# A four-layer decoder on one core: delta-rule convolutions on TensorE, state-space steps regrouped, causal masks in 32-row tiles, bias rows in bf16

### What does this kernel compute?

```python
# layer 0, mixer (delta rule), shortened
q = silu(dw_causal_conv(x @ Wq, conv_q_w))      # 4 taps a channel, k and v likewise
beta = sigmoid(x @ Wb)
delta_out = delta_rule_chunkwise(q4, k4, v4, beta)      # chunks of 32 tokens, 4 heads of 32
local_out = dw_causal_conv(vflat, local_w)      # 7 taps
mid_out = dw_causal_conv(vflat, mid_w)          # 25 taps
# 14 features a head (mean, variance, cross products of the four outputs)
# -> router MLP -> softmax -> mixture -> two RMS norms -> Wo

# layer 3, mixer (state space), 256 channels in 4 heads, 16 states a channel
dA = exp(d_t[..., None] * A)
s = s * dA + (d_t * u_t)[..., None] * B_t[:, :, None, :]
y_t = einsum('bhdn,bhn->bhd', s, C_t)

# layers 1 and 2, attention of 16 heads of 8, causal
scores = where(causal, scores, -inf)
```

### Which lines change?

The short convolutions are folded into the projections (four weight matrices for q, k and v, each scaled by a tap, on shifted inputs). The local and middle taps become products of 32 x 32 diagonal tiles. A state-space step holds 8 channels x 16 states on the partitions. The causal mask is added in four tiles of 32 rows, with the columns that are masked or kept. Bias rows become three bf16 rows. The strings of turns are placed anew: 1,199 warm products for two rounds, 1,213 for the last two; TensorE's pieces of a stream go from 830 to 754 for two rounds, VectorE's from 588 to 540. The context's preparation moves from the start of L0_cross into L0_delta.

```diff
@@ delta, TensorE
-for name, w in (("p0", "d_Wq"), ("p1", "d_Wk"), ("p2", "d_Wv"), ("beta", "d_Wb_wide")):
-    P.close(pe.matmul(t, W[w][:], hT[:], start=True, stop=True), f"{nm}.{name}")
+def project(n):
+    t = P.open(pe, f"{nm}.{n}")
+    for tp in range(CONV_K):
+        last = pe.matmul(row_tiles(t), tap_W[n][:, tp, :], hT_pad[:, :, tp:tp + L], start=tp == 0, ...)
+def taps(i):
+    for c in range(4):
+        kind, n = share_of[c][i]
+        at, diag, o = (0, local_diag, PAD - LOCAL_K + 1 + n) if kind == "local" else (1, mid_diag, n)
+        for r in range(4):
+            bank = P.bank(f"{nm}.cv{r}")
+            ins = pe.matmul(row_tiles(bank[quads[c], at * N:(at + 1) * N]), diag[quads[r], n, :],
+                            vpad[quads[r], :, o:o + L], ...)
...
+t = P.open(pe, nm + ".both", width=2 * N)
+for r in range(4):
+    last = pe.matmul(t[quads[r], :], W["blocks"][:, 5, :], parts[:, r, :], start=True, stop=True, ...)
@@ delta, ScalarE
+for r in range(4):
+    t = P.take(act, f"{nm}.cv{r}")
+    P.give(act.copy(parts[:, r, :], t), f"{nm}.cv{r}")
@@ delta, VectorE
-ins = dve.scalar_tensor_tensor(out=dst, in0=src, scalar=w[:, k:k + 1], in1=dst, op0=ALU.mult, op1=ALU.add)
...
@@ state space, TensorE
-for m in (1, 2):
-    t = P.open(pe, f"{nm}.bc{m}.{c}.{n}", width=2 * N)
-    for j in range(2):
-        last = pe.matmul(t[:, j * N:(j + 1) * N], sel_state[:, n + j, :], parts[0:96, m - 1, c, :], ...)
+names = [f"{nm}.{x}.{c}.{k}.{half}" for half in range(2) for x in ("d", "u")]
+t = [P.open(pe, n, width=2 * N) for n in names]
+for turn in range(2):
+    for a in range(4):
+        x = (a + turn) % 2
+        src = delta if x == 0 else du
+        ins = pe.matmul(t[2 * (a // 2) + x][:, a % 2 * N:(a % 2 + 1) * N],
+                        W["sel_channel"][quads[a], k, :], src[quads[a], c, :], ...)
...
-for j in range(2):
-    last = pe.matmul(total[:, c * N:(c + 1) * N], ident[:], yc[:, k % RING, j, :], ...)
+for a in range(4):
+    last = pe.matmul(total[quads[a], c * N:(c + 1) * N], W["sel_sum"][:, k, :], yc[:, a // 2, a % 2, :], ...)
@@ state space, ScalarE
-    ins = act.activation(decay[:, k % RING, j, :], dstart[:, c, :], ACT.Exp, scale=ssm_A[:, c, n + j:n + j + 1])
+    ins = act.activation(decay[:, n % RING, j, :], t[:, j * N:(j + 1) * N], ACT.Exp, scale=ssm_A[:, g:g + 1])
@@ attention, TensorE
-last = pe.matmul(v, ident_bf[:], spread((causal_T_bf if turned else causal_bf)[:], NI), ...)
+r = slice(32 * j, 32 * j + 32)
+for c in range(4):
+    part, cols = slice(32 * c, 32 * c + 32), slice(0, 32 * c + 32) if turned else slice(32 * c, L)
+    last = pe.matmul(v[part, :, cols], ident32_bf[r, :],
+                     spread((causal_T_bf if turned else causal_bf)[r, c, cols], NI), ...)
@@ bias rows, TensorE
-pe.matmul(t[:, 0:G * w].rearrange("p (s f) -> p s f", s=G), ones_row[:], spread(row, G), ...)
+pe.matmul(row_tiles(t), ones_row_bf[:], spread(bias_bf[:, k * D:(k + 1) * D], G), ...)
```

More of the change, by code:

```diff
@@ L181, in host_constants @@
     c["blocks"] = np.stack(lev + [i32 == j32], 1).astype(np.float32)
-    c["causal"] = np.where(i >= j, 0.0, -1e9).astype(np.float32)
-    c["causal_T"] = np.where(i <= j, 0.0, -1e9).astype(np.float32)
+    q32 = (p % 32)[:, None, None] + 32 * np.arange(4)[None, :, None]
+    c["causal"] = np.where(q32 >= np.arange(L), 0.0, -1e9).astype(np.float32).reshape(128, 4 * L)
+    c["causal_T"] = np.where(q32 <= np.arange(L), 0.0, -1e9).astype(np.float32).reshape(128, 4 * L)
     c["before_T"] = (i < j).astype(np.float32)
     c["head_of"] = (i // DELTA_D == np.arange(DELTA_H)[None, :]).astype(np.float32)
+    scale = [1.0 / (DELTA_D - 1) if f < 8 and f % 2 else 1.0 / DELTA_D for f in FEATURES]
+    c["feature_scale"] = np.repeat(np.array(scale, np.float32), DELTA_H)[:, None]
     c["token"] = (p[:, None] + L * np.arange(STREAMS * G)[None, :]).astype(np.float32)
@@ L609, in late_setup_dve @@
             dve.tensor_scalar(ident_root[:], ident[:], MASK_ROOT, None, ALU.mult)
-            dve.tensor_copy(causal_bf[:], W["causal"][:])
-            dve.tensor_copy(causal_T_bf[:], W["causal_T"][:])
+            for dst, name in ((causal_bf, "causal"), (causal_T_bf, "causal_T")):
+                dve.tensor_copy(dst[:].rearrange("p c k -> p (c k)"), W[name])
+            dve.tensor_copy(ident32_bf[:], W["blocks"][:, 5, :])
+            left = W["bias_rows"]
+            q.link(dve.tensor_copy(bias_bf[:], left))
+            for k in range(2):
+                q.link(dve.tensor_tensor(left, left, bias_bf[:] if k == 0 else bias_parts[0], ALU.subtract))
+                q.link(dve.tensor_copy(bias_parts[k], left))
+            q.link(dve.tensor_scalar(bias_bf[:], bias_bf[:], ident[0:3, 0:1], None, ALU.mult))
+            for k in range(2):
+                q.link(dve.scalar_tensor_tensor(out=bias_bf[:], in0=bias_parts[k], scalar=ident[0:3, k + 1:k + 2],
+                                                in1=bias_bf[:], op0=ALU.mult, op1=ALU.add))
             for n in ("Wq", "Wq_swap", "Wk", "Wk_swap", "Wv"):
@@ L717, in residual_dve, with bias_row @@
                         P.wait_given(dve, name)
-                    def bias_row(pe, t, row, start=True):
-                        w = row.shape[-1]
-                        pe.matmul(t[:, 0:G * w].rearrange("p (s f) -> p s f", s=G), ones_row[:],
-                                  spread(row, G), start=start, stop=False, skip_group_check=True)
-                    work = spare if part == "first" else scratch
+                    def bias_row(pe, t, name):
+                        k = BIASES.index(name)
+                        pe.matmul(row_tiles(t), ones_row_bf[:], spread(bias_bf[:, k * D:(k + 1) * D], G), start=True,
+                                  stop=False, skip_group_check=True)
+                    work = spare if part == "first" else scratch[:, CTX_PLACE:CTX_PLACE + 2 * N]
                     def ctx_pe(pe):
@@ L1189, in up @@
                                     w = W[wb if kind else wa]
-                                    P.close(pe.matmul(t[0:rows, :], w[:, r0:r0 + rows], hT[:], start=True, stop=True),
+                                    P.close(pe.matmul(row_tiles(t[0:rows, :]), w[:, r0:r0 + rows], hT, start=True, stop=True),
                                             f"{nm}.u{k}{n}")
@@ L1690, in add_up @@
-                            def add_up(k):
-                                c, n = steps[k]
-                                if n == 0:
+                                t = [P.open(pe, f"{nm}.wide{2 * c + h}", width=2 * N) for h in range(2)]
+                                for m in range(2):
+                                    for h in range(2):
+                                        r = slice(64 * h, 64 * h + 64)
+                                        w = W["s_rep"][r, (2 * c + m) * 128:(2 * c + m + 1) * 128]
+                                        ins = pe.matmul(t[h][:, m * N:(m + 1) * N], w, xc[r, c, :], start=True, stop=True,
+                                                        skip_group_check=True)
+                                        if m == 1:
+                                            P.close(ins, f"{nm}.wide{2 * c + h}")
@@ new lines, in pe_f @@
+                            yield from widened(0)
+                            yield
+                            P.wait_given(pe, nm + ".dtr")
+                            t = [P.open(pe, f"{nm}.dt{c}") for c in range(2)]
+                            for c in range(2):
+                                P.close(pe.matmul(t[c], W["s_dt"][quads[c], :], dtr[quads[c], :], start=True, stop=True,
+                                                  skip_group_check=True), f"{nm}.dt{c}")
+                            yield from widened(1)
@@ L1814, in dve_f @@
                             yield
-                            for n, (k, c) in enumerate(pairs):
-                                yield
-                                dve.wait_ge(ev(nm + ".high"), n + 1 + before(nm + ".high"))
-                                t = P.take(dve, f"{nm}.rows{k}{c}")
-                                P.give(dve.tensor_tensor(rest[0:96, k, c, :], t[0:96, :], parts[0:96, k, c, :], ALU.subtract),
-                                       f"{nm}.rows{k}{c}")
-                            yield
@@ new lines, in driven @@
+                            def driven(n):
+                                c, k, half = steps[n]
+                                h = 2 * c + half
+                                if n < 2 or n in (8, 9):
+                                    P.wait_given(dve, f"{nm}.wide{h}")
+                                t = P.take(dve, f"{nm}.u.{c}.{k}.{half}").rearrange("p (j t) -> p j t", j=2)
+                                P.give(dve.tensor_tensor(inp[:, n % RING], t, spread(wide[:, h, 0, :], 2), ALU.mult),
+                                       f"{nm}.u.{c}.{k}.{half}")
@@ new lines, in dve_f @@
+                            yield
+                            driven(0)
```

(163 more changed lines are left out.)

667 lines of the change are left out of this document (314 added, 353 removed).

### What did one profiled run look like?

The page is one execution under the profiler, slowest core; times in us unless marked ns, Lnnn a source line. Parts: engine busy times, 40 slices in busy tenths (PEclk is TensorE's granted clock), DMA queues, the critical chain, the costliest instruction groups (busy, mean ns, idle before and its releaser), DMA issues. The chain is left out here.

```text
span 4099.9 us, 100990 instructions
## 1 busy us (share of the span) xinstructions
PE 3809.7 (93%) x41447; PEld 2740.3 (67%) x41447; DVE 3002.7 (73%) x7740; ACT 1911.3 (47%) x4424; POOL 640.6 (16%) x924
## 2 busy tenths in 40 slices
PE   4899989999999989999989998999999999999987
PEld 3576666676666676676767666676766667666765
DVE  5668777686877868778776877868787687876762
ACT  2355444545336453464435644355543645335441
POOL 2110212111120121202111020210212012120003
PEclk6899989999999989999899998999999999999998
DMA  3300000000000000000000000000000000000012
GB/s 96 80 2 1 10 1 10 1 5 6 5 7 1 9 2 9 2 2 9 2 10 2 1 10 1 10 2 1 10 1 10 1 9 2 7 2 1 4 37 69
DMA packets 52824, 46.00 MB, mean 11 GB/s; under 512 B 8354, under 2 KB 48914, under 8 KB 52126
## 3 DMA queue, kind: packets, MB, share of 16 engines
q1 hardware_dynamic: 48076, 32.94, 3.0%
q0 software_dynamic: 2560, 5.79, 0.4%
q10 hardware_dynamic: 1714, 0.63, 0.1%
HBM read 27.25 MB, written 12.62 MB: 10 GB/s over the span
## 5 line engine op out<-in xcount | busy, mean ns | idle before, releaser
L2560 PE MATMUL banks<-ident_bf 128*128 128x256 bf16 x4887 | 699.3, 284 | 56.0 <-issue 21.7
L2560 PEld LDWEIGHTS banks<-ident_bf 128*128 128x128 bf16 x4887 | 486.5, 103 | 196.1 <-issue 58.4
L1014 DVE TENSOR_REDUCE scratch<-banks 128x4 f32<-128x512 f32 x512 | 324.0, 684 | 91.0 <-PE banks L838 37.8
L865 PE MATMUL banks<-scratch 32*128 32x512 f32 x2048 | 346.2, 655 | 8.5 <-DVE scratch L1849 5.1
L980 ACT ACTIVATE scratch<-banks 128x512 f32<-128x512 f32 x512 | 269.0, 601 | 154.6 <-PE banks L835 73.3
L1698 PE MATMUL banks<-scratch,w_ident 128*128 128x256 f32 x1024 | 283.4, 401 | 56.2 <-DVE scratch L1849 55.3
L423 ACT ACT_TABLE_LOAD x254 | 325.9, 1283 | 12.0 <-PE banks L1190 7.4
L1843 DVE TENSOR_TENSOR_SCAN scratch<-scratch 128x512 f32<-128x512 f32 x256 | 314.3, 1228 | 10.8 <-ACT scratch L1786 5.9
L1786 ACT ACTIVATE scratch<-scratch,ssm_A 128x256 f32<-128x256 f32 x512 | 229.2, 501 | 183.6 <-DVE scratch L1843 171.8
L686 POOL TENSOR_TENSOR 0_rstd<-0_var,minus_half 128x2 f32<-128x2 f32 x96 | 77.8, 810 | 1177.3 <-DVE 0_var L704 954.9
L1363 ACT ACTIVATE scratch<-banks,w_e_b 128x256 f32<-128x256 f32 x448 | 193.6, 475 | 143.6 <-PE banks L1319 142.5
(11 more groups left out here) (513 smaller groups left out, 7708.7 us busy)
## 6 DMA issues: line engine op xcount, KB each, us to landing
expert_in<-scratch SPq DMA_DIRECT2D x1, 4112.0 KB, 27.1
experts<-in_e_W SPq DMA_DIRECT2D x14, 256.0 KB, 5.6
scratch<-expert_in SPq DMA_DIRECT2D x2, 1542.0 KB, 12.2
w_e_W<-in_e_W SPq DMA_DIRECT2D x3, 704.0 KB
experts<-in_e_w SPq DMA_DIRECT2D x1, 1792.0 KB, 7.9
experts<-in_e_w SPq DMA_DIRECT2D x2, 896.0 KB, 11.9
scratch<-expert_in SPq DMA_DIRECT2D x2, 514.0 KB, 4.2
1_xres<-in_x SPq DMA_DIRECT2D x8, 128.0 KB, 2.5
```

What stands on the lines that cost most here:

```text
L865: last = pe.matmul(row_tiles(t), lhs[r, col(s)], rhs[r, s], start=True, stop=letter == "S" and mask is None, skip_group_check=True)
L1014: P.give(dve.tensor_reduce(negm[:, s, NI * j:NI * j + NI], row_tiles(t), X, ALU.max, negate=True), f"{nm}.S{s}{j}")
L2560: pe.matmul(banks[:, bank, 0:N].rearrange("p (s f) -> p s f", s=G), ident_bf[:], spread(ident_bf[:], G), start=True, stop=True, skip_group ...
```

### How fast was the old version?

| | |
|---|---|
| time, median of 3 | 4097.43 us |
| profiled execution: its own time, span | 4101.76 us, 4099.9 us |
| mean granted TensorE clock | 0.951 of full |
| TensorE busy, products | 3809.7 us (93%), 41,447 |
| TensorE busy, weight loads | 2740.3 us (67%) |
| VectorE busy | 3002.7 us (73%), 7,740 instructions |
| ScalarE busy | 1911.3 us (47%) |
| GpSimd busy | 640.6 us (16%) |
| warm products in the turns, two rounds / last two | 1,193 / 1,308 (three times two rounds, one last two) |

### What did the forecast say?

TensorE was taken to bound most of a round and VectorE parts of it; TensorE's sum of 4,097 us less about 200 us of its own work gave 3,890 us, between 3,780 and 4,000.

### Faster or slower?

Faster: a run takes 3.5% less time than it did.

The changed kernel takes 3950.75 us (median of 4, 3945.59 to 3954.8) against 4093.36 us before: 143 us less, a ratio of 0.9652 (95% interval 0.963 to 0.9674).

A forecast was written before the change was run, and what follows sets the result against it.

The forecast's parts named there:

- the masks: Causal masks on TensorE, 68.3 us for each of the two orientations, should halve.
- TensorE's sum would go down by about 200 us and the kernel with it: TensorE's own work over the whole kernel falls by about 200 us, taking its sum from 4,097 to about 3,890.
- the state rows: State rows on TensorE, 185.1 us, become f32 products in four row tiles, 110 to 130 us.
- The taps in 32 x 32 tiles: Convolution taps moved from VectorE to TensorE: 2,048 products of 32 x 32 tiles, put at 80 us.
- the folded projections: Short convolutions folded into projections on TensorE: 144 more products at 0.40 us, 58 us added.
- the sums over states: 1,024 identity products on TensorE that add the states, 283.4 us, become four side by side, leaving 107 us.
- The number of warm products hardly changes: TensorE's warm products, which have no result, go only from 4,887 to 4,810.
- VectorE's savings have no term in the forecast: VectorE's 400 us would allow more gain, but come free mostly where TensorE is already full.
- The way to the other side: 32 x 32 taps not side by side, state products waiting for banks: TensorE gains 250 us, about 4,150; slower 0.06.

### Why was the prediction right in direction and too large?

**The main cause.** The 143 us come from shorter work on TensorE and VectorE under an order of turns that was placed for it, and the largest piece of TensorE's work that a run puts back is the sum over states. Shown: with these sums put back alone in the changed kernel (an identity of 128 x 128 in place of four 128 x 32 tiles side by side) 135 us are gone again, TensorE's busy time is 144 us longer and the span of the profiled execution 132, at nearly the same clock (0.970 against 0.972). Shown too: neither the warm products (the products without a reader that fill TensorE's order) nor a higher clock is needed for the gain. With all warm products left out of both kernels the changed one is still 124 us faster (4074.2 against 4198.2 us), at a lower clock (0.862 against 0.875).

Not shown: that the shorter work brings the 143 us by itself. In the kernel before, narrower sums alone gain 25 us, leaving out 29 of the 32 local and middle taps on VectorE alone 28 us, and both 54 us, which is about their sum. The other 89 us belong to what else the change has (the turns placed anew, the rest of VectorE's work, the masks) and to how its parts work together. No run separates these, and the order of turns without the shorter work was not tried.

**How the two engines hang together.** In the state-space steps of the kernel before VectorE was busy 52.6 of 56 us, partly with the other stream's work. Narrowing TensorE's sums there left the stretch within 1 us of its length and VectorE busy 53.4 us. In the changed kernel VectorE runs 59 instructions there in place of 85, the stretch is 44 us long, and TensorE, busy 43.2 of them, is nearly full as well: with the identity sums back it becomes 51 us, with VectorE waiting 7 us for the sums. VectorE's room in this stretch does not come from the taps, which run in another section: without most of them the steps of the kernel before stay at 56 to 59 us, and with 30 VectorE instructions added to each delta section, whose results nobody reads, those of the changed kernel stay at 44. What left the stretch is the other stream's work, by the new order of turns and the moved preparation of the context; that is read from the traces.

**TensorE's sum would go down by about 200 us and the kernel with it: the right path, too large a number.** TensorE's whole busy time fell by 151 us (3809.7 to 3659.0), its idle time hardly changed (290.2 to 284.8), and the profiled span fell by 156. So the forecast of about 3,890 (4,097 less 200 is 3,897) against 3,951 measured is mostly a sum of TensorE's work that was too favourable. The term that failed is that of the state rows: spread as f32 in four row tiles they were to fall from 185.1 to 110 to 130 us and took 183.0. Counted from the start of one record to the start of the next, they even rose from 131 to 169 us. The taps in 32 x 32 tiles cost 103.4 us (80 forecast) and the folded projections 62.5 us more (31.0 to 93.5; 58 forecast), while the sums over states fell to 81.7 (107 forecast) and the masks from 136.4 to 60.5 us (a half forecast). By their busy times these five terms come to 114 us less, where the forecast has 160 to 180. The projections came close by luck: 144 f32 products were priced at 0.40 us, the mean duration of one record, but each is two records, and the 288 added records took 0.217 us each.

**The number of warm products hardly changes: right, and their time did not grow either.** They are 4,887 and 4,810, and from the start of one record to the start of the next each took 131 ns before and 130 after. The busy time of their group grew from 699.3 to 769.0 us, but the time in which nothing but warm products ran fell from 544 to 484: they stand in 1,350 unbroken runs where there were 763, so that more of them run at the same time as a product of another kind. The Trainium skill, "Trainium Kernel Development and Optimization", Performance Expectations, calls the busy time of products a bad measure of how close a kernel is to its limit, because products are pipelined. The trace agrees: TensorE was 93% busy before and after, and the time shared by a warm product and another one went from 155 to 285 us.

**VectorE's savings have no term in the forecast, because they would lie mostly where TensorE is already full: borne out in the kernel before, not in the changed one.** VectorE lost 366 us (410 estimated) and its idle time grew by 210. In the kernel before, 184 us less of VectorE's busy time gained 28 us. In the changed kernel 187 us more, the 30 added instructions in each delta section, cost 171: each of those sections got about 12 us of it and grew by 11 to 12.5. TensorE waited 75 us more over the span, and the same products kept it busy 109 us longer while the clock fell from 0.972 to 0.950, some 85 us of that by the estimate from the time at the lower level. So relief of VectorE in the delta section is needed for the gain, and part of what it is worth came through TensorE's waits and the clock; how much each part is worth is not separated. The place of the added work is a rival: 14 of the 30 instructions of a section stand in one piece ahead of the step that takes the norms of q and k, where the kernel before has 8 local and middle taps ahead of that step and 6 behind it. Whether this made them dearer was not tried.

**The clock rose with the change.** It was at its lower level, half of full, for 401 us of the span before and for 220 after, TensorE being busy 277 and 163 of them. Half of the difference in busy time, some 57 us, is an estimate of the most that the higher clock can have saved within the 143. The forecast has no term for it, and the pair without warm products shows that a gain of this size can do without it.

**The way to the other side did not come.** It had the 32 x 32 taps not running side by side and the state products waiting for banks. The taps did run side by side: 4,096 records took 103.4 us, 0.025 us each, where a full-width f32 record of the same 256 columns took 0.277 us in the sums before, 11 times as long. Tiles of 32 rows took 0.089 us a record, 3.1 times less. The Trainium skill, "TensorE: Matmul & The Clock Gate", Part 3 (packing small matmuls), gives 10.6 times for sixteen such tiles and 3.07 for four row tiles, measured at 512 columns; this case's rows agree (11 and 3.1). And TensorE was idle only 15.9 us in all ahead of the state products.

Of the masks, 32 us came back when they alone were undone, for 36 us more of TensorE's own work (its busy time without that of the warm products' group). What the bias rows and the removed splitting of the state rows are worth was not tried.

### What carries over to other kernels?

Where two engines are both nearly full, look at the stretch that sets the length: narrowing TensorE's sums where VectorE was busy 94% of the stretch shortened it by about 1 us, and undoing them where both engines were full lengthened it by 7. A sum over one engine's work gives the direction and the size of a gain if each term is right, but busy times of pipelined products overlap, and "busy time less one group" shifts when the order shifts: compare the engine's whole busy time, or count from start to start, before calling a group dearer. And a piece undone in a kernel whose order was placed for it can cost more than the same piece gains where the order was placed without it (135 against 25 us here), so test both ways before giving it a price.

### What did the runs show of the hardware?

Leaving the warm products out lowered the granted clock from 0.951 to 0.875 and cost 101 us in the kernel before, from 0.972 to 0.862 and 123 us in the changed one, though their groups had been busy for 699 and 769 us. Without warm products, longer sums (177 us more in their group) raised the clock from 0.862 to 0.891, and the kernel became only 52 us slower. An f32 product stands in the trace as two records (1,024 for 512 sums), which a count has to allow for.
